# A graph layer on one Trainium2 core: one-hots of eight destination pairs with the pair as the innermost index

## The chip, the cores and the metric

The kernel runs on one core of one Trainium2 chip. The metric is device time in microseconds for one execution. Lower is better.

## The reference

The reference applies two graph layers to `x` (6250 nodes, 96 features) with 206250 directed edges. The edges come sorted by destination `dst`. Cut to what matters:

```python
h = jnp.maximum(_layernorm(x), 0.0)
m = h[src] + edge_attr                                   # layer 0: sum messages, then an MLP
aggr = jax.ops.segment_sum(m, dst, num_segments=N_NODES)
x = x + (1.0 + eps[0]) * h + relu(aggr @ W1 + b1) @ W2 + b2
h = jnp.maximum(_layernorm(x), 0.0)                      # layer 1: attention along the edges
q, k, v = h[dst] @ qW, h[src] @ kW, h[src] @ vW          # 4 heads of 24
exp_s = jnp.exp(jnp.clip(sum(q * k over a head), -10, 10))
w = exp_s / (segment_sum(exp_s, dst)[dst] + 1e-8)
x = x + (h + segment_sum(w * v, dst))
```

## The kernel before, in words

Nodes are padded to 49 tiles of 128 (`NT` = 49, `P` = 128). The kernel turns the edge list into a dense matrix that counts how many edges run between each two nodes. With that matrix both layers become matmuls. There are three stages:

1. `prelude` (lines 131 to 398): the layer norm of `x`, and the tables `codes` and `lanes`. A *pair* is two destinations that follow one another (`DW` = 2). All edges of one pair lie in one window of 128 edges, one edge to a partition. Column w of `codes` holds, for each edge of pair w, a number between 0 and 97 (source tile times two plus which of the two destinations, in a permuted order). Column w of `lanes` holds the source's place within its tile, 0 to 127. Both are f16.
2. `graph` (line 400 on): the edge loop, which this change touches. It goes over the 49 tiles of 128 destinations, 64 pairs each.
3. `attention` (line 1051 on): reads the counts back and does layer 1 densely, over 14 chunks of columns by 49 tiles.

**The edge loop.** All five engines run the same sequence of tiles, written out by `all_tiles`: two tiles to a turn of a hardware loop. Tile b has 16 half-groups `hg` of four pairs. DVE works in groups `gi` of eight pairs (`G` = 8), two half-groups each. In each tile:

- DVE makes two one-hots for a group. Line 738 compares the counting row `iota` (0 to 97 in the permuted order) with the eight codes, which gives `code_oh`. Line 740 compares `place` (0 to 127) with the eight lanes, which gives `lane_oh`. Both are f16 and have two buffers. In the kernel before, each is laid out pair first: `[pair, 98]` and `[pair, 128]`. So the second operand repeats one code along the innermost index.
- PE multiplies them (line 1006): per pair, `lane_oh` of that pair is the stationary operand (128 x 128) and `code_oh` of that pair the moving one (128 x 98). The result in `grp` counts edges by source. Four pairs fill one of the two halves of `grp`.
- ACT copies each half of `grp` into `slab` (line 902), a tile of counts with the sources on partitions.
- PE also takes the *slab of the tile before* through 13 batches of four source tiles (`turn`, lines 974 to 983): each source tile is multiplied with `hpart` into `acc` (line 978) and transposed into `tp` (line 981). ACT copies `tp` to `rowsT` (line 882) and, for every second batch, issues the store of the counts itself (line 887).
- `attrs` (line 985) sums the edge attributes with a one-hot that DVE makes in groups 0 and 4 (`dst_oh`, line 747).
- The *node steps* of the tile two before run in between: POOL adds four partial sums in three additions (lines 635, 637, 639), then PE, ACT and DVE do the MLP, the norm and the q, k, v products (`node_aT` in half-group 1, `node_hidden` in 3, `node_mlp` in 6, `node_h2T` in 11, `node_qkv` in 13). DVE runs `node_first` after group 4 and `node_second` after group 5. `node_second` waits for ACT's square root (line 854), which stands in half-group 10 of ACT's order.

The order on each engine is fixed by this code, and engines meet through semaphores. PE waits for a group's one-hots (`oh_ready`) at every even half-group, and for ACT's copy of the half-group two before (`slab_part`). DVE may be two groups ahead of PE (line 736 waits for `grp_ready` of the group two before). In half-group 1, PE first does the first batch of `turn` and then waits at `node_aT` for POOL's third addition.

```python
dve.tensor_tensor(code_oh[:, s, :, :], iota[:, :].unsqueeze(1).to_broadcast([P, G, CODE]),
                  codes[:, cols].unsqueeze(2).to_broadcast([P, G, CODE]), ALU.is_equal)
```

Of the kernel before, what the change touches and what calls it, by code (L numbers as in the profile page):

```python
# [21 lines left out]
F16 = mybir.dt.float16  # L22
# [5 lines left out]
P = 128  # L28
# [17 lines left out]
G = 8  # L46
# [3 lines left out]
CODE = DW * NT  # L50
# [52 lines left out]
def tools(nc, ctx):  # L103

    def sb(name, shape, dt):
        return ctx.enter_context(nc.sbuf_tensor(name, shape, dt))

    def ps(name, shape, dt=F32):
        return ctx.enter_context(nc.psum_tensor(name, shape, dt))

    def sem(name):
        return ctx.enter_context(nc.semaphore(name))

    return sb, ps, sem


def linker(eng, done):

    n = [0]

    def link(ins):
        n[0] += 1
        ins.then_inc(done, 1)
        eng.wait_ge(done, n[0])

    return link
# [274 lines left out]
def graph(nc, src, dst, attr, W1, b1, W2, b2, qW, kW, vW, h_d, xe_d, aggr_d, dstf_d, count_d, xh_d, q_d, hpart, codes,  # L401
# [3 lines left out]
    with ctx:  # L405
        sb, ps, sem = tools(nc, ctx)
# [4 lines left out]
        attr_w = sb("attr_w", [P, 2, CPT, CK, D], F32)  # L411
        dst_w = sb("dst_w", [P, 2, 2, CPT, CK], F32)
        rel = sb("rel", [P, 2, 2, CPT, CK], F32)
        code_oh = sb("code_oh", [P, 2, G, CODE], F16)
        lane_oh = sb("lane_oh", [P, 2, G, P], F16)
        dst_oh = sb("dst_oh", [P, 2, CPT, CK, CD], F32)
        iota_i = sb("iota_i", [P, CODE], I32)
        iota = sb("iota", [P, CODE], F16)
        place_i = sb("place_i", [P, P], I32)
        place = sb("place", [P, P], F16)  # L420
# [44 lines left out]
        grp = ps("grp", [P, 2, 512])  # L465
# [22 lines left out]
        def late(eng, s, value):  # L488

            if not (isinstance(value, int) and value <= 0):  # L490
                eng.wait_ge(s, value)
# [5 lines left out]
        def all_tiles(eng, tile):  # L497

            tile(0, 0, True, False, False)
            tile(1, 1, True, True, False)  # L500
            tile(2, 0, True, True, True)
            tile(3, 1, True, True, True)
            with eng.Fori(0, (NT - 5) // 2) as i:
                tile(2 * i + 4, 0, True, True, True)
                tile(2 * i + 5, 1, True, True, True)
            tile(NT - 1, 0, True, True, True)
            tile(NT, 1, False, True, True)
            tile(NT + 1, 0, False, False, True)
# [166 lines left out]
        def _(dve):  # L675
            link = linker(dve, set_done)
# [7 lines left out]
            dve.tensor_copy(seat[:, :], place_i[:, 0:CD])  # L684
            dve.tensor_copy(lane[:, :], lane_i[:, :])
            link(dve.tensor_copy(ident16[:, :], ident[:, :]))
            dve.wait_ge(spare_s, 1)
            dve.tensor_scalar(spare[:, 1:2], spare[:, 0:1], CLIP, None, ALU.mult).then_inc(spare_s, 1)

# [2 lines left out]
            def turn_weights():  # L692
                dve.wait_ge(w_in, 112)
                dve.tensor_scalar(wqk[:, 0, 2:4, :], wqk[:, 0, 2:4, :], -1.0, None, ALU.mult).then_inc(w_turned, 1)
# [36 lines left out]
            with dve.If(fast == 1):  # L731
                def tile(b, par, windows, turns, node):
                    for gi in range(NGT):
                        if windows:
                            g, s = b * NGT + gi, gi % 2
                            late(dve, grp_ready, 2 * g - 2)
                            cols = bass.ds(b * WT + gi * G, G)
                            dve.tensor_tensor(code_oh[:, s, :, :], iota[:, :].unsqueeze(1).to_broadcast([P, G, CODE]),  # L738
                                              codes[:, cols].unsqueeze(2).to_broadcast([P, G, CODE]), ALU.is_equal)
                            dve.tensor_tensor(lane_oh[:, s, :, :], place[:, :].unsqueeze(1).to_broadcast([P, G, P]),  # L740
                                              lanes[:, cols].unsqueeze(2).to_broadcast([P, G, P]),
                                              ALU.is_equal).then_inc(oh_ready, 1)
                            if gi % 4 == 0:
                                h = gi // 4
                                dve.wait_ge(rel_ready, 2 * b + h + 1)
                                late(dve, attr_done[h], b)
                                dve.tensor_tensor(dst_oh[:, h, :, :, :].rearrange("p w k d -> p (w k) d"),
                                                  seat[:, :].unsqueeze(1).to_broadcast([P, CPT * CK, CD]),
                                                  rel[:, par, h, :, :].rearrange("p w k -> p (w k)").unsqueeze(2)
                                                  .to_broadcast([P, CPT * CK, CD]), ALU.is_equal).then_inc(dst_ready, 1)  # L750
                            if isinstance(b, int) and b == 0 and gi == 0:
                                turn_weights()
                        if node and gi == 4:
                            node_first(b - 2)
                        if node and gi == 5:
                            node_second(b - 2)
                all_tiles(dve, tile)
# [181 lines left out]
        def _(pe):  # L939
# [32 lines left out]
            with pe.If(fast == 1):  # L972
                def turn(st, par, batch):

                    n = st * NBATCH + batch
                    late(pe, tp_used, n - 1)
                    for j, t in enumerate(tiles_of(batch)):
                        pe.matmul(acc[:, par, 0:3 * D], slab[:, par, t, :],  # L978
                                  hpart[:, t, :, :].rearrange("p a f -> p (a f)"),
                                  start=(t == 0), stop=(t == NT - 1), skip_group_check=True)  # L980
                        last = pe.matmul(tp[:, (par + batch) % 2, j * P:(j + 1) * P], slab[:, par, t, :], ident16[:, :],  # L981
                                         start=True, stop=True)
                    last.then_inc(tp_ready, 1)

                def attrs(b, par, h):
                    pe.wait_ge(dst_ready, 2 * b + h + 1)
                    pe.wait_ge(attr_in[h], 16 * CPT * b + 16 * CPT)
                    if h == 0:
                        late(pe, rows_ready, b - 1)
                    for k in range(CK):  # L990
                        for w in range(CPT):
                            last = pe.matmul(acc[CD * w:CD * w + CD, par, 3 * D:4 * D], dst_oh[:, h, w, k, :],
                                             attr_w[:, h, w, k, :], start=(h == 0 and k == 0), stop=(h == 1 and k == CK - 1),
                                             skip_group_check=True)
                    last.then_inc(attr_done[h], 1)

                def tile(b, par, windows, turns, node):
                    for hg in range(NH):
                        if windows:
                            s = hg // 2 % 2  # L1000
                            if hg % 2 == 0:
                                pe.wait_ge(oh_ready, b * NGT + hg // 2 + 1)
                            late(pe, slab_part, b * NH + hg - 1)
                            for w in range(HG):
                                i = hg % 2 * HG + w
                                last = pe.matmul(grp[:, hg % 2, w * CODE:(w + 1) * CODE], lane_oh[:, s, i, :],  # L1006
                                                 code_oh[:, s, i, :], start=True, stop=True)
                            last.then_inc(grp_ready, 1)
                            if hg == 5:
                                attrs(b, par, 0)  # L1010
                            elif hg == 13:
                                attrs(b, par, 1)
                        if turns and batch_at(hg) is not None:
                            if hg == 1:
                                pe.wait_ge(slab_part, b * NH)
                            turn(b - 1, 1 - par, batch_at(hg))
                        if node:
                            if hg == 1:
                                pe.wait_ge(aggr_s, b - 1)
                                node_aT(b - 2)  # L1020
                            elif hg == 3:
                                node_hidden(b - 2)
                            elif hg == 6:
                                node_mlp(b - 2)
                            elif hg == 11:
                                node_h2T(b - 2)
                            elif hg == 13:
                                node_qkv(b - 2)
                all_tiles(pe, tile)
# [290 lines left out]
```

## Time and profile before

| | |
|---|---|
| median of 3 runs | 3502.63 us (3501.26 to 3506.08) |
| the profiled execution's own time | 3502.81 us |
| its span in the trace | 3501.0 us |
| mean granted TensorE clock | 0.932 of full speed |
| edge loop, first to last PE work of tiles 0 to 48 | about 166 to 1490 us |
| busy over the span | PE 67%, DVE 85%, ACT 69%, POOL 48% |

Read it stage by stage. The share of DVE over the span is a mean of two stages, and DVE is at nine tenths or more of each slice only in the attention stage. In the edge loop it is at seven tenths, as is PE. So what a shorter DVE operation is worth there cannot be read from the busy times. It has to be read from the waits: in which place of a tile PE stands still, and what ends the standstill.

### The profile page before, as it was taken

Reading aid. Unit: us, or ns where it says so; the run is one execution under the profiler, and the core shown is the slowest. Engines: PE = TensorE matmul, PEld = TensorE weight load, DVE = VectorE, ACT = ScalarE, POOL = GpSimd, SP = SyncE. Lnnn points to the kernel's source line nnn. Section 1 sums busy time; section 2 is a strip of 40 time slices with the busy share of each in tenths; the row PEclk is TensorE's granted clock in tenths of the full one; section 3 lists DMA queues with packets and bytes.
Section 4 is the critical chain, followed back from the end, with each engine's and each line's share of the span. In section 5 each row is a group of like instructions: output and inputs, shape, how many; then the busy total and the mean of one; then the engine's idle time right before and its main releaser. Section 6 shows DMA issues by size and latency. Waiting matters only on the chain. (4 is left out here: it accounts for less than half of the span.)

```text
span 3501.0 us, 75545 instructions
## 1 busy us (share of the span) xinstructions
PE 2342.6 (67%) x23829; PEld 1118.3 (32%) x23829; DVE 2964.6 (85%) x3573; ACT 2411.1 (69%) x3937; POOL 1681.0 (48%) x1016
## 2 busy tenths in 40 slices
PE   0177777777777777766666666666666666666666
PEld 0155555555555555521111111111111111111111
DVE  5587777777777777669999999999999999999998
ACT  1255555555555555568888888888788888878887
POOL 4311111111111111147777777777677777777776
PEclk9688888888888888879999999999999999999999
DMA  5465555556555565533323323333233232323232
GB/s 158 104 201 192 205 197 194 194 192 207 194 197 190 195 208 191 181 106 85 86 83 87 87 85 84 84 87 86 81 86 89 83 86 84 91 82 85 84 89 61
DMA packets 326618, 451.59 MB, mean 129 GB/s; under 512 B 119859, under 2 KB 287611, under 8 KB 326373
## 3 DMA queue, kind: packets, MB, share of 16 engines
q1 hardware_dynamic: 267433, 283.20, 29.0%
q10 hardware_dynamic: 57340, 162.18, 11.8%
q0 software_dynamic: 1600, 3.24, 0.3%
q8 instruction: 117, 1.92, 0.2%
q14 instruction: 128, 1.05, 0.1%
HBM read 270.38 MB, written 178.12 MB: 128 GB/s over the span
## 5 line engine op out<-in xcount | busy, mean ns | idle before, releaser
L1239 POOL TENSOR_TENSOR wa<-wa,counts 128x896 f32<-128x896 f32 x686 | 1429.1, 2083 | 534.3 <-ACT wa L1219 534.3
L1153 PE MATMUL sca<-qb,kb 32*128 32x448 f32 x2744 | 712.6, 595 | 629.9 <-DVE wa L1287 610.0
L1256 DVE SCALAR_TENSOR_TENSOR wb<-scb,counts 128x896 f32<-128x896 f32 x686 | 749.1, 1092 | 72.9 <-issue 9.0
L902 ACT ACTIVATE slab<-grp 128x392 f16<-128x392 f32 x784 | 386.3, 503 | 582.1 <-PE grp L1006 551.9
L1287 DVE TENSOR_SCALAR wa<-sca 128x896 f32<-128x896 f32 x686 | 740.8, 1080 | 0.0
L1215 ACT ACTIVATE scb<-scb 128x896 f32<-128x896 f32 x686 | 618.8, 902 | 163.0 <-DVE scb L1282 162.9
L1153 PE MATMUL scb<-qb,kb 32*128 32x448 f32 x2744 | 712.6, 596 | 0.0
L1219 ACT ACTIVATE wa<-wa 128x896 f32<-128x896 f32 x686 | 652.8, 952 | 18.0
L1166 PE MATMUL acc<-wb,vb 128*32 128x448 f32 x2744 | 657.5, 558 | 2.5 <-POOL wa L1239 2.5
L1166 PE MATMUL acc<-wa,vb 128*32 128x448 f32 x2744 | 657.5, 558 | 0.0
L978 PE MATMUL acc<-hpart,slab 128*128 128x288 f16 x2401 | 584.4, 321 | 47.1 <-ACT rowsT L882 44.8
L1153 PEld LDWEIGHTS sca<-qb,kb 32*128 32x128 f32 x2744 | 208.2, 185 | 1181.5 <-DVE wa L1287 1145.2
L738 DVE TENSOR_TENSOR code_oh<-iota,codes 128x784 f16<-128x784 f16 x392 | 391.0, 998 | 184.0 <-PE grp L1006 177.7
L981 PE MATMUL tp<-ident,slab 128*128 128x128 f16 x2401 | 516.0, 238 | 0.0
L740 DVE TENSOR_TENSOR lane_oh<-place,lanes 128x1024 f16<-128x1024 f16 x392 | 486.8, 1242 | 0.0
L1211 ACT ACTIVATE scb<-scb 128x448 f32<-128x448 f32 x686 | 362.2, 528 | 160.2 <-PE scb L1153 160.0
L1006 PE MATMUL grp<-code_oh,lane_oh 128*128 128x98 f16 x3136 | 288.9, 222 | 268.2 <-DVE lane_oh L740 195.6
L1282 DVE TENSOR_SCALAR scb<-scb 128x448 f32<-128x448 f32 x686 | 433.7, 632 | 31.5 <-PE scb L1153 30.8
L624 POOL TENSOR_TENSOR rel<-dst_w,base 128x20 f32<-128x20 f32 x98 | 32.0, 347 | 731.4 <-DMA dst_w<-dstf_d 731.4
L882 ACT ACTIVATE rowsT<-tp 128x512 f32<-128x512 f32 (+1 forms) x637 | 365.2, 573 | 6.5 <-PE tp L981 6.0
L978 PEld LDWEIGHTS acc<-hpart,slab 128*128 128x128 f16 x2401 | 262.0, 109 | 155.1 <-ACT rowsT L882 67.1
L1006 PEld LDWEIGHTS grp<-code_oh,lane_oh 128*128 128x128 f16 x3136 | 206.5, 106 | 319.7 <-issue 138.5
(153 smaller groups left out, 1889.0 us busy)
## 6 DMA issues: line engine op xcount, KB each, us to landing
counts<-count_d SPq DMA_DIRECT2D x686, 224.0 KB, 2.5
count_d<-rowsT ACTq DMA_DIRECT2D x294, 512.0 KB, 3.5
attr_w<-in_edge_attr SPq DMA_DIRECT2D x392, 240.0 KB, 4.4
keys_d<-srct SPq DMA_DIRECT2D x1, 6875.0 KB
dst_w<-dstf_d SPq DMA_DIRECT2D x196, 5.0 KB, 3.6
count_d<-rowsT ACTq DMA_DIRECT2D x49, 64.0 KB, 4.5
q_d<-qt SPq DMA_DIRECT2D x49, 64.0 KB, 3.5
qb<-q_d SPq DMA_DIRECT2D x14, 224.0 KB, 2.6
```

Source lines behind the costliest of these rows:

```text
L740: dve.tensor_tensor(lane_oh[:, s, :, :], place[:, :].unsqueeze(1).to_broadcast([P, G, P]), lanes[:, cols].unsqueeze(2).to_broadcast([P, G, ...
L978: pe.matmul(acc[:, par, 0:3 * D], slab[:, par, t, :], hpart[:, t, :, :].rearrange("p a f -> p (a f)"), start=(t == 0), stop=(t == NT - 1), ...
L981: last = pe.matmul(tp[:, (par + batch) % 2, j * P:(j + 1) * P], slab[:, par, t, :], ident16[:, :], start=True, stop=True)
L1006: last = pe.matmul(grp[:, hg % 2, w * CODE:(w + 1) * CODE], lane_oh[:, s, i, :], code_oh[:, s, i, :], start=True, stop=True)
L1153: last = pe.matmul(bank, kb[32 * q:32 * q + 32, t * P:(t + 1) * P], qb[32 * q:32 * q + 32, par, :], start=True, stop=True)
L1166: last = pe.matmul(acc[32 * q:32 * q + 32, par, 0:CW], vb[:, t, q, :], w[:, ring(t), h, :], start=(t == 0), stop=(t == NT - 1))
L1215: act.activation(scb[:, (par + t) % 2, :, 0:CW], scb[:, (par + t) % 2, :, 0:CW], ACT.Exp, scale=-1.0).then_inc(exp_b, 1)
L1219: act.activation(wa[:, r, :, :], wa[:, r, :, :], ACT.Exp).then_inc(exp_a, 1)
L1239: pool.tensor_tensor(wa[:, r, :, :], wa[:, r, :, :], cnt[:, t % C, :].unsqueeze(1).to_broadcast([P, 2, CW]), ALU.mult).then_inc(w_a, 1)
L1256: dve.scalar_tensor_tensor(out=wb[:, ring(t), :, :], in0=scb[:, (par + t) % 2, :, 0:CW], scalar=REST_LO, in1=cnt[:, t % C, :].unsqueeze(1) ...
L1282: dve.tensor_scalar(scb[:, (par + t) % 2, 1, 0:CW], scb[:, (par + t) % 2, 1, 0:CW], 0.0, None, ALU.max).then_inc(relu_1, 1)
L1287: dve.tensor_scalar(wa[:, r, :, :], sca[:, :, 0:CW], CLIP, -CLIP, ALU.min, ALU.max).then_inc(clip_a, 1)
```

## The change

The two one-hots get the pair as the innermost index: `[98, pair]` and `[128, pair]`, eight f16 values in a row, 16 bytes. The counting rows are stored eight times over, once before the loop (`iota_g`, `place_g`), so that the first operand of the comparison is one dense run. The second operand is now the eight codes themselves, read in order and repeated 98 or 128 times. On PE the operands of a pair are then a column of these tiles: 128 weights and 98 moving columns that lie 16 bytes apart in each partition, where before they lay side by side.

```diff
-        code_oh = sb("code_oh", [P, 2, G, CODE], F16)
-        lane_oh = sb("lane_oh", [P, 2, G, P], F16)
+        code_oh = sb("code_oh", [P, 2, CODE, G], F16)
+        lane_oh = sb("lane_oh", [P, 2, P, G], F16)
+        iota_g = sb("iota_g", [P, CODE, G], F16)
+        place_g = sb("place_g", [P, P, G], F16)
...
             link(dve.tensor_copy(ident16[:, :], ident[:, :]))
+            link(dve.tensor_copy(iota_g[:, :, :], iota[:, :].unsqueeze(2).to_broadcast([P, CODE, G])))
+            link(dve.tensor_copy(place_g[:, :, :], place[:, :].unsqueeze(2).to_broadcast([P, P, G])))
...
-                            dve.tensor_tensor(code_oh[:, s, :, :], iota[:, :].unsqueeze(1).to_broadcast([P, G, CODE]),
-                                              codes[:, cols].unsqueeze(2).to_broadcast([P, G, CODE]), ALU.is_equal)
-                            dve.tensor_tensor(lane_oh[:, s, :, :], place[:, :].unsqueeze(1).to_broadcast([P, G, P]),
-                                              lanes[:, cols].unsqueeze(2).to_broadcast([P, G, P]),
+                            dve.tensor_tensor(code_oh[:, s, :, :], iota_g[:, :, :],
+                                              codes[:, cols].unsqueeze(1).to_broadcast([P, CODE, G]), ALU.is_equal)
+                            dve.tensor_tensor(lane_oh[:, s, :, :], place_g[:, :, :],
+                                              lanes[:, cols].unsqueeze(1).to_broadcast([P, P, G]),
                                               ALU.is_equal).then_inc(oh_ready, 1)
...
-                                last = pe.matmul(grp[:, hg % 2, w * CODE:(w + 1) * CODE], lane_oh[:, s, i, :],
-                                                 code_oh[:, s, i, :], start=True, stop=True)
+                                last = pe.matmul(grp[:, hg % 2, w * CODE:(w + 1) * CODE], lane_oh[:, s, :, i],
+                                                 code_oh[:, s, :, i], start=True, stop=True)
```

No instruction of the loop changes its place, and no wait is added or taken away there. DVE has two copies more, once, ahead of the loop.

## Rows read from the trace of the kernel before

**Rows 1.** Busy time of the stretch from tile 1 to tile 48.

```profile
core 0: us, PE busy (x) PEld busy (x) DVE busy (x) ACT busy (x) POOL busy (x), PEclk, DMA share, GB/s
182.18:1490.00 1307.82, 954.51 (x12488) 756.38 (x12489) 984.77 (x1332) 732.17 (x1819) 164.83 (x240) 0.88 0.57 196
```

**Rows 2.** Waits, 182.18 to 1490: waiter, awaited, us in total, times, longest.

```profile
DVE code_oh L738 <- PE grp L1006: 176.5, 100, 3.9
PE grp L1006 <- DVE lane_oh L740: 149.9, 141, 2.2
```

**Rows 3.** One-hots and their matmuls by source line, ns minimum/median/maximum.

```profile
L738 DVE TENSOR_TENSOR code_oh<-iota,codes x392: 960/974/4604, 149.3 to 1479.2; 128x784 f16<-128x784 f16 x196
L740 DVE TENSOR_TENSOR lane_oh<-place,lanes x392: 1209/1218/3719, 150.2 to 1480.0; 128x1024 f16<-128x1024 f16 x196
L1006 PE MATMUL grp<-code_oh,lane_oh x3136: 203/208/288, 166.3 to 1482.7; 128*128 128x98 f16 x196
```

**Rows 4.** Timeline of DVE in the prelude: start us, us, engine, line, operation.

```profile
121.55 0.42 DVE L379 TENSOR_SCALAR kpart<-krow 128x512 int32<-128x512 int32 x1
...
123.68 0.22 DVE L379 TENSOR_SCALAR kpart<-krow 128x128 int32<-128x128 int32 x1
```

**Rows 5.** Timeline of PE, one tile: half-groups 2, 4, 8, 9, 10, 12, 13, 14.

```profile
807.29 0.53 PE L1006 MATMUL grp<-code_oh,lane_oh 128*128 128x98 f16 x4
...
810.81 0.35 PE L1006 MATMUL grp<-code_oh,lane_oh 128*128 128x98 f16 x4
...
816.98 0.30 PE L978 MATMUL acc<-hpart,slab 128*128 128x288 f16 x1 [0.18 <-ACT rowsT L882]
...
818.64 0.30 PE L978 MATMUL acc<-hpart,slab 128*128 128x288 f16 x1 [0.59 <-ACT rowsT L882]
...
820.05 0.35 PE L1006 MATMUL grp<-code_oh,lane_oh 128*128 128x98 f16 x4 [0.52 <-DVE lane_oh L740]
...
824.61 0.35 PE L1006 MATMUL grp<-code_oh,lane_oh 128*128 128x98 f16 x4 [2.13 <-DVE lane_oh L740]
...
826.94 0.66 PE L968 MATMUL pn<-h2T,wqk 96*128 96x128 f32 x4
...
827.64 0.53 PE L1006 MATMUL grp<-code_oh,lane_oh 128*128 128x98 f16 x8
```

**Rows 6.** The same tile: DVE's groups 5 and 6 around `node_second`.

```profile
818.71 1.22 DVE L740 TENSOR_TENSOR lane_oh<-place,lanes 128x1024 f16<-128x1024 f16 x1
821.55 0.16 DVE L724 RECIPROCAL rstd<-rstd 128x1 f32<-128x1 f32 x1 [1.63 <-ACT rstd L854]
...
822.37 0.98 DVE L738 TENSOR_TENSOR code_oh<-iota,codes 128x784 f16<-128x784 f16 x1
823.26 1.22 DVE L740 TENSOR_TENSOR lane_oh<-place,lanes 128x1024 f16<-128x1024 f16 x1
```

**Rows 7.** The turn to the next tile, all engines, up to `node_aT` (line 947).

```profile
830.97 0.55 POOL L635 TENSOR_TENSOR aggr<-sums 128x96 f32<-128x96 f32 x1 [8.88 <-ACT sums L895]
...
831.23 1.13 DVE L738 TENSOR_TENSOR code_oh<-iota,codes 128x784 f16<-128x784 f16 x1
...
831.60 1.00 POOL L637 TENSOR_TENSOR aggr<-aggr,sums 128x96 f32<-128x96 f32 x1
...
832.28 1.40 DVE L740 TENSOR_TENSOR lane_oh<-place,lanes 128x1024 f16<-128x1024 f16 x1
832.68 1.25 POOL L639 TENSOR_TENSOR aggr<-aggr,sums 128x96 f32<-128x96 f32 x1
...
834.06 0.44 PE L947 MATMUL pn<-ident,aggr 128*96 128x128 f32 x1 [1.59 <-POOL aggr L639]
```

**Rows 8.** POOL's first addition in all tiles, ns minimum/median/maximum.

```profile
L635 POOL TENSOR_TENSOR aggr<-sums x48: 384/546/2592, 203.4 to 1485.4; 128x96 f32<-128x96 f32 x48
```

**Rows 9.** Timeline of tile 0: the wait for the first edge data, and a later group.

```profile
160.54 0.82 DVE L747 TENSOR_TENSOR dst_oh<-seat,rel 128x640 f32<-128x640 f32 x1 [9.13 <-POOL rel L624]
...
176.12 0.83 PE L1006 MATMUL grp<-code_oh,lane_oh 128*128 128x98 f16 x8 [1.92 <-DVE lane_oh L740]
```

## The prediction

> **What bounds the kernel now.** I read the stretches first, then the waits, then one tile on the timeline. The tiles 1 to 48 of the edge loop take 1308 us, 27.2 us a tile, and DVE is busy for 985 of them, PE for 955 [rows 1]. Neither is full, so each waits for the other or for a third. In the waits, DVE stood 176.5 us for PE before a new group, and PE stood 149.9 us for DVE's one-hots [rows 2]. The second number is what faster one-hots can give back at once: 3.1 us a tile.
>
> The timeline of one tile says where. PE runs half-groups 2 to 9 without a wait for DVE, stops 0.52 us before half-group 10 and 2.13 us before half-group 12 [rows 5]. Both stops lie where DVE's order mixes the one-hots with the node steps. Group 6 is made only after `node_second`, which DVE began at 821.55 when ACT's square root came. Its two one-hots began at 822.37, and PE went on at 824.61 [rows 5, 6].
>
> A third place is hidden in POOL. At the turn to the next tile PE waits for POOL's three additions, 1.59 us at `node_aT` [rows 7]. An addition takes 0.384 us at its shortest and 0.546 in the median [rows 8]. In the shown tile they take 0.55, 1.00 and 1.25 us, just while DVE makes the one-hots of group 2, which themselves take 1.13 and 1.40 us there, above their medians of 0.974 and 1.218 [rows 3, 7]. So the two slow each other, and POOL's last addition ends 0.25 us after DVE's last one-hot (833.93 against 833.68). The attention stage has none of the changed instructions; I leave it as it is.
>
> **The change part by part.**
>
> *DVE's one-hots.* 240 elements more cost 244 ns [rows 3], 1.02 ns an element. No row has a two-source operation at twice that. One-source operations with unit steps do it: 384 elements more cost 0.20 us, 0.52 ns each [rows 4]. So the new price lies between no gain and half the element time. I take the half, since all three operands are now 16 bits wide with an innermost step of one, where before one of them repeated a value. That saves 784 x 0.51 = 0.40 and 1024 x 0.51 = 0.52, together **0.92 us a group**, 361 us of DVE's busy time over 392 groups. Most of it lies beside PE's work and is worth nothing.
>
> The Trainium skill (VectorE: DVE Perf Modes, the perf-mode tier table) says the same of two-source operations: two elements a cycle for dense 16-bit operands and one otherwise. No run here shows it yet.
>
> *PE's operands.* 64 pairs a tile are now read in steps of 16 bytes. No row has a strided operand on PE. Four pairs take 0.35 us at the full clock, so with 0.208 us for the last one they follow each other every 46 ns. At the low clock they take 0.53 us, with 0.288 for the last: every 81 ns, one column in 0.83 ns [rows 3, 5]. The floor of the new price is 46 ns (nothing lost). As the ceiling I take the nearest row with wider reads, the four-byte matmuls of `node_qkv`: 0.66 us for four [rows 5], 0.31 us more a half-group. A gain is excluded, for the work is the same. I take the middle, 81 ns, as though a column came at half the rate: **+0.14 us a half-group** at the full clock, and nothing at the low clock, at which half-groups 2 and 3 run (0.53 us) [rows 5].
>
> *The two copies* (784 and 1024 elements, at most 1 and 1.2 us by rows 3) stand before the first group. After it DVE waits 9.13 us for the first edge data [rows 9], so they are hidden. Without that cover they cost 2.2 us once. No DMA, queue or wait is moved.
>
> *Walking the tile with these prices.*
> 1. Half-groups 4 to 7: PE is the bound, 4 x 0.14 = +0.56. Half-groups 8 and 9 add nothing, because PE waits 0.18 and 0.59 us for ACT there [rows 5] and their 0.14 goes into that.
> 2. Half-group 10: PE was ready 0.52 before 820.05, at 819.53; now at 820.09. The one-hots ended at 819.93 [rows 6], now 0.92 earlier and 0.42 later (the MLP product waits for the matmuls of half-groups 4 to 6), at 819.43. So PE starts at +0.04, and its four pairs bring ACT's square root to +0.18. What is late next is PE itself, no longer DVE.
> 3. Half-group 12: group 6 follows the square root, so +0.18 - 0.92 = -0.74. PE still waits there, so the 0.14 of half-group 11 is free.
> 4. Half-groups 12, 13 and 14: +0.42, in all -0.32. Half-groups 15, 0 and 1 lie beside ACT's chain at the turn of the tile.
> 5. The turn: DVE's group 2 takes about 1.5 us where it took 2.45 (831.23 to 833.68). POOL has 3 x 0.384 = 1.15 us to do, of which it did 0.26 before DVE began, 0.64 while DVE ran and 0.25 after it. At that rate it does 0.40 in the new 1.5 us, and the other 0.49 after 832.75, to 833.24: **-0.7** against 833.93. PE has been waiting since 832.47 (834.06 - 1.59), so it follows.
>
> Together -1.02 us a tile. Tiles 2 to 48 have node steps and one-hots (48 first additions [rows 8], the last of them for a tile without one-hots): 47 x -1.02 = -48. Tile 0, in which PE waits up to 1.92 us for a group [rows 9], and tile 1 give some 4 more. The sum is -52 against the profiled execution's 3502.8 us, which is the median of the runs (3502.6) to 0.2 us: **3451 us**.
>
> Without a price on PE the same walk gives -0.52 at half-group 10, -0.92 at group 6, -0.7 at the turn: -2.14 x 47 = -101, with tiles 0 and 1 -106: 3397. The Trainium skill speaks against the change here (SBUF — State Buffer, the paragraph on cachelines): SBUF has lines of 16 bytes, an access needs at least two hits in a line for the full rate, and each step to a new line pays. The new operands have one hit in a line. The page gives no figure, and no row here shows a stride; by the rule alone the sum would be above 3397 by an unknown amount.
>
> **The rivals.**
> - *Strides cost PE nothing*: 3397, as above. No row speaks for or against it; it is the end that lies at what the same matmuls do now.
> - *PE becomes the bound and loses more than DVE gave* (slower). The place is half-groups 4 to 7, 10 and 12 to 14: eight half-groups a tile in which PE ends the wait. Each further 0.15 us there costs 8 x 0.15 = 1.2 us a tile, more than the gain of 1.02. So it decides from about 0.27 us a half-group, some 115 ns a pair against 46. At the ceiling, +0.31: 8 x 0.17 = +1.36 on -1.02, and 0.3 for half-groups 2 and 3, +0.65 x 47 = +31: 3533. It would be so if the weights, 128 of them 16 bytes apart, came at one in 0.83 ns or worse and could no longer hide behind 98 columns. The skill's rule on lines (SBUF — State Buffer) is what would make it so, for weights and columns alike. Nothing in the trace speaks against it.
> - *DVE gets no faster*: the second operand repeats a run of eight, and if that keeps one element a cycle, only PE's price is left. The walk gives +0.42 at half-group 10 (the MLP is later), +0.56 at group 6 and +0.98 in all, 47 x 0.98 = +46: 3549; with free strides, no change.
> - *DVE was the bound everywhere*: -361 us, 3142. DVE's 176.5 us of waiting for PE [rows 2] speak against it. I give it nothing.
>
> **How the numbers follow.** The forecast (half time on DVE, 60 to 105 ns a pair on PE) gets 0.42, free strides 0.28, PE's loss 0.16, a price near the break-even 0.05, DVE unchanged 0.09. About 0.2% (7 us) is what a measurement of this kernel can tell from no change. Faster than that: 0.42 + 0.28 = 0.70. Within it: the break-even and a part of DVE unchanged, 0.06. Slower: 0.24. The range takes in free strides and most of PE's loss: 3390 to 3535. The likeliest case alone, 60 to 105 ns a pair, runs by the walk (8 half-groups a tile) from 3420 to 3490.
>
> **What would show it.** The one-hots at about 575 and 700 ns. Four pairs at the full clock at about 0.5 us; 0.35 means free strides, 0.65 the loss. PE's wait before half-group 10 gone, the one before half-group 12 near 1.1 us (2.13 - 0.92 - 0.14). POOL's second and third additions shorter, PE's wait at `node_aT` near 0.9. The attention stage as long as before. I am wrong if the one-hots keep their times, if PE's waits for them go and the tile does not shorten, or if the loop shortens by over 110 us.

## The result, and the profile after

The changed kernel takes **3579.66 us** (median of 4 runs, 3579.09 to 3583.36) against 3502.36 for the kernel before (4 runs). The ratio is 1.0225, 95% interval 1.0212 to 1.0237: 77 us slower, where 3451 was forecast. It lies outside the range.

First the stretches of the changed kernel, with the columns of [rows 1]: tiles 1 to 48, then attention.

```profile
182.00:1566.00 1384.00, 1279.98 (x12455) 991.50 (x12454) 634.40 (x1331) 754.58 (x1811) 83.70 (x235) 0.91 0.54 185
1566.00:3577.00 2011.00, 1362.42 (x11178) 345.87 (x11177) 1879.18 (x2134) 1648.08 (x2096) 1445.41 (x708) 0.98 0.30 86
```

The loop takes 1384 us where it took 1308 [rows 1]. DVE is busy for 634 us of it instead of 985, PE for 1280 instead of 955. The attention stage takes 2011 us in both kernels (3501 - 1490 before). So the whole difference is in the loop, and PE is now busy for 92% of it.

Now the lines of the changed operations, as in [rows 3] (ns minimum/median/maximum).

```profile
L742 DVE TENSOR_TENSOR code_oh<-iota_g,codes x392: 557/568/4604, 150.8 to 1562.0; 128x784 f16<-128x784 f16 x196
L744 DVE TENSOR_TENSOR lane_oh<-place_g,lanes x392: 681/685/4128, 151.3 to 1562.4; 128x1024 f16<-128x1024 f16 x196
L1010 PE MATMUL grp<-code_oh,lane_oh x3136: 336/357/385, 166.4 to 1567.5; 128*128 128x98 f16 x196
```

DVE did what was forecast: 568 and 685 ns where the text expected about 575 and 700. 240 elements more cost 117 ns, 0.49 each, against 1.02 before. A matmul went from 208 to 357 ns.

The waits of the loop show who now waits (columns as in [rows 2]).

```profile
DVE code_oh L742 <- PE grp L1010: 473.1, 242, 3.3
PE grp L1010 <- DVE lane_oh L744: 54.4, 47, 1.2
PE pn L951 <- POOL aggr L641: 1.0, 2, 0.5
```

DVE's wait for PE rose from 176.5 to 473.1 us. PE's wait for the one-hots fell from 149.9 to 54.4, once a tile. PE no longer waits for POOL at the turn of the tile.

PE's timeline of one tile, half-groups 10, 11 and 12, answers to [rows 5].

```profile
803.87 0.88 PE L1010 MATMUL grp<-code_oh,lane_oh 128*128 128x98 f16 x4
805.30 0.87 PE L1010 MATMUL grp<-code_oh,lane_oh 128*128 128x98 f16 x4
808.19 0.92 PE L1010 MATMUL grp<-code_oh,lane_oh 128*128 128x98 f16 x4 [1.19 <-DVE lane_oh L744]
```

Four pairs take 0.87 us where they took 0.35. With 0.357 for the last, they follow each other every 171 ns; the forecast had 81, and its ceiling was +0.31 us for four. No wait stands before half-group 10, and one of 1.19 us before half-group 12 (forecast: near 1.1). That match is luck: with the measured price the text's own sum, 2.13 - 0.92 - 0.50, gives 0.71.

### The profile page after: what moved, and what is told of

Read it like the earlier page. It is cut to its first block and busy times, and to the rows that moved or that the text cites. A ratio compares the mean times of both kernels' runs of the same rounds, so it can differ in the third digit from the quotient of the medians.

```text
span 3577.6 us, 75547 instructions
## 1 busy us (share of the span) xinstructions
PE 2671.4 (75%) x23829; PEld 1359.1 (38%) x23829; DVE 2609.8 (73%) x3575; ACT 2437.0 (68%) x3937; POOL 1599.1 (45%) x1016
## 5 line engine op out<-in xcount | busy, mean ns | idle before, releaser
L1010 PE MATMUL grp<-code_oh,lane_oh 128*128 128x98 f16 x3136 | 679.9, 356 | 143.8 <-DVE lane_oh L744 95.1
L742 DVE TENSOR_TENSOR code_oh<-iota_g,codes 128x784 f16<-128x784 f16 x392 | 230.8, 589 | 484.7 <-PE grp L1010 478.4
L982 PE MATMUL acc<-hpart,slab 128*128 128x288 f16 x2401 | 572.9, 316 | 1.9 <-ACT slab L906 1.6
L985 PE MATMUL tp<-ident,slab 128*128 128x128 f16 x2401 | 503.2, 234 | 0.0
L1010 PEld LDWEIGHTS grp<-code_oh,lane_oh 128*128 128x128 f16 x3136 | 403.4, 148 | 242.0 <-ACT slab L906 78.1
L626 POOL TENSOR_TENSOR rel<-dst_w,base 128x20 f32<-128x20 f32 x98 | 20.8, 233 | 776.2 <-DMA dst_w<-dstf_d 776.2
L744 DVE TENSOR_TENSOR lane_oh<-place_g,lanes 128x1024 f16<-128x1024 f16 x392 | 280.5, 716 | 0.0
```

The costliest lines, as they stand in the source:

```text
L982: pe.matmul(acc[:, par, 0:3 * D], slab[:, par, t, :], hpart[:, t, :, :].rearrange("p a f -> p (a f)"), start=(t == 0), stop=(t == NT - 1), ...
```

## The experiments

**Which operand costs.** Two kernels in which only one of the two tiles has the pair innermost. The other is made and read as before. The diffs here and below show the lines that matter, against the changed kernel where nothing else is said. For the moving operand alone:

```diff
-        lane_oh = sb("lane_oh", [P, 2, P, G], F16)
+        lane_oh = sb("lane_oh", [P, 2, G, P], F16)
...
-                                last = pe.matmul(grp[:, hg % 2, w * CODE:(w + 1) * CODE], lane_oh[:, s, :, i],
+                                last = pe.matmul(grp[:, hg % 2, w * CODE:(w + 1) * CODE], lane_oh[:, s, i, :],
                                                  code_oh[:, s, :, i], start=True, stop=True)
```

> Only code_oh, the moving operand, has the pair innermost; lane_oh is laid out and made as in the kernel before. In the changed kernel four pairs took 0.87 us, 171 ns from one to the next, where the kernel before had 46. Theory A (the stride of the moving columns costs): still about 171 ns a pair, code_oh at 0.57 us, lane_oh at 1.22, and a time of 3580 to 3610. Theory B (the stride of the weights costs): about 46 ns a pair, and the 0.40 us a group that code_oh saves gives 3440 to 3480.

And for the weights alone:

```diff
-        code_oh = sb("code_oh", [P, 2, CODE, G], F16)
+        code_oh = sb("code_oh", [P, 2, G, CODE], F16)
...
-                                                 code_oh[:, s, :, i], start=True, stop=True)
+                                                 code_oh[:, s, i, :], start=True, stop=True)
```

> Only lane_oh, the stationary operand, has the pair innermost; code_oh as in the kernel before. Theory A (moving columns): about 46 ns a pair, lane_oh at 0.69 us, code_oh at 0.97, and 3430 to 3470. Theory B (weights): about 171 ns a pair and 3580 to 3610. If both operands cost, both this run and the one with the moving operand alone lie between 46 and 171 ns.

They take 3667.64 and 3490.11 us (one run each), beside 3502.87 for the kernel before. A group of four on PE's timeline (start us, us, operation), with the moving operand alone:

```profile
807.04 0.86 PE L1008 MATMUL grp<-code_oh,lane_oh 128*128 128x98 f16 x4
```

The same with the weights alone:

```profile
806.42 0.40 PE L1008 MATMUL grp<-code_oh,lane_oh 128*128 128x98 f16 x4
```

The last of the four takes 0.354 us (median) in the first and 0.226 in the second. So it is (0.86 - 0.354) / 3 = 169 ns a pair with the moving columns 16 bytes apart, and (0.40 - 0.226) / 3 = 58 ns with the weights so. The moving operand is the cause; the weights cost 12 ns over the 46 of before. Theory A had the cause right and both times too low: the first lies 58 us above its range, the second 20. The first is taken up under the price alone. Why the second is late was not tested; its loop ran at a granted clock of 0.85.

**How the price grows with the step.** The same one-hots with four and with two pairs innermost, and the matching slices on PE:

```diff
-        code_oh = sb("code_oh", [P, 2, CODE, G], F16)
+        code_oh = sb("code_oh", [P, 2, G // 2, CODE, 2], F16)
...
-                            dve.tensor_tensor(code_oh[:, s, :, :], iota_g[:, :, :],
-                                              codes[:, cols].unsqueeze(1).to_broadcast([P, CODE, G]), ALU.is_equal)
+                            dve.tensor_tensor(code_oh[:, s, :, :, :], iota_g[:, :, :, :],
+                                              codes[:, cols].rearrange("p (h k) -> p h k", k=2).unsqueeze(2)
+                                              .to_broadcast([P, G // 2, CODE, 2]), ALU.is_equal)
...
-                                                 code_oh[:, s, :, i], start=True, stop=True)
+                                                 code_oh[:, s, i // 2, :, i % 2], start=True, stop=True)
```

> Four pairs innermost instead of eight, in both operands: PE's steps are 8 bytes, and the one-hots keep their fast form with runs of four. Theory L (two hits in a 16-byte line give the full rate, one does not): 46 ns a pair and about 3397, the walk of the prediction without a price on PE (3380 to 3420). Theory S (the price grows with the step, 171 ns at 16 bytes): about 85 ns a pair and 3440 to 3470. Theory N (any step but one costs in full): 171 ns and about 3580.

> Two pairs innermost, in both operands: PE's steps are 4 bytes, the one-hots have runs of two. Theories L and S: 46 ns a pair, one-hots at 0.57 and 0.69 us, and about 3397 (3380 to 3420). Theory N: 171 ns and about 3580. If runs of two are too short for the fast form on DVE, the one-hots are at 0.97 and 1.22 us and the time is that of the kernel before, 3502.

With four innermost it takes 3448.66 us (3432.04 to 3469.65), ratio 0.983, 0.9787 to 0.9874. With two it takes **3404.30** (3398.86 to 3406.17), ratio 0.9721, 0.9705 to 0.9737. A group of four on PE's timeline at the full clock, with four innermost:

```profile
821.14 0.53 PE L1012 MATMUL grp<-code_oh,lane_oh 128*128 128x98 f16 x4
```

And with two innermost:

```profile
815.97 0.35 PE L1012 MATMUL grp<-code_oh,lane_oh 128*128 128x98 f16 x4
```

The last of the four takes 0.270 and 0.209 us, which gives 87 ns a pair at 8 bytes and 47 at 4. By the price, theory S was right, and L and N fell. The time of the first says less, for its four runs spread over 38 us. A last run has the moving columns 32 bytes apart (DVE fills the first eight of 16 values) and the weights 4:

```diff
+        code_oh = sb("code_oh", [P, 2, CODE, 2 * G], F16)
+        lane_oh = sb("lane_oh", [P, 2, G // 2, P, 2], F16)
```

> The moving operand with a step of 32 bytes (the tile padded to 16 values a row), the weights with two pairs innermost, 4 bytes, where they cost nothing. If the price follows the bytes from the first to the last column (46, 86 and 171 ns at 4, 8 and 16 bytes): 340 ns a pair and 3850 or more. If it stops growing once each column lies in a line of its own: 171 ns and about 3600 to 3670.

It took 3576.45 us (one run). Four of its pairs on PE's timeline:

```profile
808.54 0.88 PE L1011 MATMUL grp<-code_oh,lane_oh 128*128 128x98 f16 x4
```

With 0.358 for the last that is 174 ns, the same as at 16 bytes, so the price does not grow from 16 to 32. The time came out below the 3600 to 3670 expected and equal to the changed kernel's, whose weights are 16 bytes apart. So behind columns that slow the weights' own step costs nothing that can be seen; the moving operand alone, with dense weights, had 169 ns against 171.

**Is it the reading alone?** The changed kernel, with PE's reads dense:

```diff
-                                last = pe.matmul(grp[:, hg % 2, w * CODE:(w + 1) * CODE], lane_oh[:, s, :, i],
-                                                 code_oh[:, s, :, i], start=True, stop=True)
+                                last = pe.matmul(grp[:, hg % 2, w * CODE:(w + 1) * CODE],
+                                                 lane_oh[:, s, i * P // G:(i + 1) * P // G, :].rearrange("p a g -> p (a g)"),
+                                                 code_oh[:, s, :, :].rearrange("p a g -> p (a g)")[:, i * CODE:(i + 1) * CODE],
+                                                 start=True, stop=True)
```

> The changed kernel in all but PE's two operands: each matmul of the one-hots reads 128 weights and 98 columns that lie side by side in the new tiles, not every eighth value. So the counts are not those of the graph: this leaves out the picking of a pair and keeps DVE's new one-hots as they are. Theory (all of the loss is the stride that PE reads with): 46 ns a pair, one-hots at 0.57 and 0.69 us, and the time of the kernel with two pairs innermost, 3395 to 3412. Rival (the new one-hots disturb PE in another way): 3560 or more.

It takes 3400.78 us (3400.13 to 3402.77), ratio 0.9714, 0.9698 to 0.973, with 208 ns a matmul, as the theory expected. Every instruction of DVE is that of the changed kernel. So the step with which PE reads costs the changed kernel 179 us, and without it the change would gain 101.

**The price on PE alone.** Two attempts. The first fills the new tiles by the old comparison, `lane_oh` likewise:

```diff
+                            dve.tensor_tensor(code_oh[:, s, :, :].rearrange("p c g -> p g c"), iota[:, :].unsqueeze(1).to_broadcast([P, G, CODE]),
+                                              codes[:, cols].unsqueeze(2).to_broadcast([P, G, CODE]), ALU.is_equal)
```

> The new tiles, with the pair innermost, read by PE as in the changed kernel, but filled by the comparison of the kernel before (the repeated code innermost, written with steps of 16 bytes). It has the price on PE without the gain on DVE. One-hots at 0.97 and 1.22 us or above, 171 ns a pair. Theory (the gain on DVE is real also where PE is slow): the walk's 0.92 us before half-group 12 and up to 1.0 us at the turn come back, 47 x 0.9 to 47 x 1.9 on 3580, so 3620 to 3670, and more if the granted clock falls. Rival (with PE as the bound the faster one-hots are worth nothing): 3580.

It takes 5644.94 us, ratio 1.6122 (1.609 to 1.6154). This settles nothing, because DVE itself became slow. Its lines from 190 us on:

```profile
L738 DVE TENSOR_TENSOR code_oh<-iota,codes x387: 3630/3900/3992, 193.9 to 3618.7; 128x784 f16<-128x784 f16 x194
L740 DVE TENSOR_TENSOR lane_oh<-place,lanes x388: 4881/4922/5028, 188.4 to 3622.2; 128x1024 f16<-128x1024 f16 x194
```

Written in steps of 16 bytes, the same comparison takes four times as long: 240 elements more cost 1022 ns, 4.3 each, against 1.02 before. The second attempt leaves DVE as before, and PE reads the *old* tiles in steps of 16 bytes, the weights in the same way as the columns shown (against the kernel before):

```diff
-                                                 code_oh[:, s, i, :], start=True, stop=True)
+                                                 code_oh[:, s, :, :].rearrange("p g c -> p (g c)")
+                                                 .rearrange("p (c g) -> p c g", g=G)[:, :, i], start=True, stop=True)
```

> The kernel before, its one-hots and all, but PE reads both operands in steps of 16 bytes out of the old tiles (every eighth value of the eight pairs' one-hots, so the counts are not those of the graph). It has the price on PE alone, without the gain on DVE. One-hots at 0.97 and 1.22 us, 171 ns a pair. Walk of the prediction with +0.50 us a half-group: +2.3 at half-group 10, +0.5, no gain at group 6, +1.5 in half-groups 12 to 14 and 0.8 in 2 and 3, 5.1 less what PE now waits for POOL (1.6), 3.5 x 47 = 165: 3640 to 3690. Rival (with PE as the bound the faster one-hots are worth nothing): 3580.

It takes 3747.28 us (two runs), ratio 1.0703, 1.0672 to 1.0734. The price alone is 246 us, and the faster one-hots gave 168 of them back in the changed kernel. So the rival that they are worth nothing there fell, and the walk's 165 was too small by 81. Some 27 us of that are PE's wait for POOL, which the walk took as gone: 22.3 us in 39 waits are left, 0.57 a tile. Another part shows in the granted clock, the last number but two in a row of stretches. The price alone:

```profile
182.00:1740.00 1558.00, 1388.23 (x12522) 1070.08 (x12515) 996.47 (x1334) 760.16 (x1824) 109.17 (x238) 0.84 0.48 165
```

The moving operand alone, most of its loop and then two stretches around half-group 12 of one tile:

```profile
182.00:1560.00 1378.00, 1252.61 (x11697) 905.20 (x11696) 792.25 (x1253) 708.17 (x1705) 80.31 (x223) 0.84 0.51 176
...
812.00:814.00 2.00, 0.70 (x5) 0.48 (x6) 2.00 (x4) 0.00 (x0) 0.00 (x0) 1.00 0.63 260
814.00:816.00 2.00, 2.00 (x13) 1.37 (x11) 0.78 (x1) 1.14 (x3) 0.00 (x0) 0.53 0.01 2
```

Both run the loop at 0.84 of the full clock, where the changed kernel has 0.91 and the kernel before 0.88 [rows 1]. In both, PE stands longer before half-group 12, and shortly after it the clock falls from 2.4 to 1.2 GHz, here at about 814, after a wait of 1.72 us for the one-hots (1.95 with the price alone). In the tiles looked at that is a second fall, beside the one at the turn. In the changed kernel (1.19 us of waiting) it does not fall there. What this second fall costs was not measured by itself.

**The turn of the tile.** The kernel before with one wait more, and the kernel with two pairs innermost with the same wait:

```diff
                             late(dve, grp_ready, 2 * g - 2)
+                            if node and gi == 2:
+                                dve.wait_ge(aggr_s, b - 1)
```

> The kernel before with one wait more on DVE: the one-hots of group 2 start only after POOL's third addition. It tests whether DVE's one-hots hold up POOL there. Theory: three additions of about 0.39 us (before 0.55, 1.00 and 1.25), PE's 1.6 us of waiting ahead of line 947 nearly gone, group 2 still ready in time for half-group 4, 47 x 1.5 = 70 us, so 3425 to 3445. Rival (the additions are slow for another reason, or something else is late next): 3495 or more; DVE's delay alone would make it slower than 3502.

> The kernel with two pairs innermost (3404) and the same wait of DVE's group 2 for POOL's third addition. There the additions take 0.39, 0.59 and 0.71 us and PE waits 0.5 us ahead of node_aT in the tile looked at. Theory: additions of 0.39 us, 47 x 0.5 = 24 us less, 3375 to 3390. Rival (what the wait gives at the turn, it takes by a later group 2): 3404 or more.

The first takes 3413.95 us (3413.40 to 3415.26), ratio 0.9751, 0.9735 to 0.9767. The second takes **3332.72** (3332.25 to 3333.28), ratio 0.9518, 0.9502 to 0.9534. POOL's three additions in the first, by source line:

```profile
L635 POOL TENSOR_TENSOR aggr<-sums x49: 385/390/925, 204.1 to 1425.0; 128x96 f32<-128x96 f32 x49
L637 POOL TENSOR_TENSOR aggr<-aggr,sums x49: 385/386/1247, 204.6 to 1425.5; 128x96 f32<-128x96 f32 x49
L639 POOL TENSOR_TENSOR aggr<-aggr,sums x49: 385/386/387, 206.0 to 1425.9; 128x96 f32<-128x96 f32 x49
```

The stretch of tiles 1 to 48 in the first (columns of [rows 1]):

```profile
182.00:1406.00 1224.00, 923.37 (x12453) 740.39 (x12452) 974.16 (x1332) 727.28 (x1809) 87.34 (x236) 0.93 0.61 209
```

In the second the stretch takes 1133 us, at 0.93 too. PE's wait for POOL at `node_aT`, in the kernel before (182.18 to 1490) and in the first (182 to 1380):

```profile
PE pn L947 <- POOL aggr L639: 84.9, 48, 2.4
PE pn L949 <- POOL aggr L639: 30.6, 45, 1.6
```

The additions fall to 0.39 us each, from 0.55, 1.00 and 1.25 [rows 7], which are also the medians of the kernel before. That POOL was held up by DVE's one-hots is shown: only their start was moved. The gain, 88 us, is more than the 70 expected, and 3333 is better than the 3375 to 3390 expected: both times lie below their ranges, and the mechanism is right with its size too small. PE's wait for POOL went from 1.77 to 0.68 us a tile, which is 51 of the 88. It was expected nearly gone. Both loops have a granted clock of 0.93, where the kernel before has 0.88 and that with two innermost 0.90. Between 400 and 640 us, TensorE is at 1.2 GHz for about 6.8 us at every turn of the kernel before. With the wait only every second turn has such a stretch, of about 3.4 us, and a second one of that length follows the wait before half-group 12 just ahead of that turn. So the shorter standstill at the turn goes with half the time at 1.2 GHz. How much of the surplus is the clock's was not measured by itself.

## Why the prediction was wrong

*DVE's one-hots.* Right: 0.94 us saved a group (974 + 1218 - 568 - 685 ns), forecast 0.92. The Trainium skill's tier table (VectorE: DVE Perf Modes), with twice the rate for a two-source operation on dense 16-bit operands, is borne out by the lines of the changed operations: 0.49 ns an element against 1.02.

*PE's operands.* **This is the step that failed**, by its size. The text took +0.14 us a half-group, with a ceiling of +0.31, and put the break-even at 0.27. Measured: 4 x (171 - 46) = +0.50. The rival "PE becomes the bound and loses more than DVE gave" is what happened. It named the weights as the likely cause, and that was wrong too: it is the moving columns (169 ns a pair with these alone, 58 with the weights alone). Two choices were poor. The half rate was taken from the low clock, a row that shows no strided read at all. The four-byte matmuls were taken as the ceiling, though they bound a wider read, not a strided one. With no row of the kind there was no ceiling, and the range should have said so.

*The walk with the measured price.* Half-groups 4 to 7 give +2.0 and half-group 8 +0.3, so half-group 10 starts at -0.5 + 2.3 = +1.8. Its own pairs make it +2.3, group 6 takes 0.9 off, and half-groups 12 to 14 add 1.5: +2.9. At the low clock four pairs take 0.91 us (half-group 2 at 818.11 us, in a stretch with a granted clock of 0.50; 0.53 before), +0.8 for half-groups 2 and 3, where the text had nothing: +3.7. At the turn PE waited 1.6 us for POOL in the shown tile (1.77 in the mean of 48 waits, which would give +1.9) and now does not at all: +2.1, against the text's -0.7 for that term. From the starts of the `node_aT` matmul, in the kernel before and the changed one, a tile takes (1504.2 - 206.4) / 48 = 27.04 us and (1586.9 - 209.3) / 48 = 28.70. By source line, before:

```profile
L947 PE MATMUL pn<-ident,aggr x49: 442/443/450, 206.4 to 1504.2; 128*96 128x128 f32 x49
```

And in the changed kernel:

```profile
L951 PE MATMUL pn<-ident,aggr x49: 414/421/448, 209.3 to 1586.9; 128*96 128x128 f32 x49
```

So +1.66 was measured. The walk is 0.4 us a tile too long. The granted clock, 0.91 against 0.88, goes that way, but what it is worth was not measured.

*Free strides.* The walk without a price on PE gave 3397; the dense reads measured 3401, two pairs innermost 3404. So the other terms together had the right size. One by one they had not. With two innermost, PE gets back about 1.0 us a tile at the turn, not 0.7: 0.5 of its wait for POOL (84.9 us in 48 waits before, 62.3 in 49 now), and a wait of 0.49 for the one-hots that the text does not have. [rows 2] counts 141 such waits, three a tile, and the third is at 828.66, before half-group 0 of the next tile. Against that, PE waits 0.45 us a tile longer for ACT's copies of `grp` (93.8 us, 72.3 before). So it is partly luck that the sum comes so near.

*The turn.* The mechanism was right and is shown by the added wait. Its size depends on who is late: -0.7 was the text's number. With PE slow and the one-hots fast, as in the changed kernel, the wait vanishes (1.77 us a tile less). With PE as slow and the old one-hots, 0.57 us of it are left.

*The Trainium skill's rule on lines* (SBUF — State Buffer, the paragraph on cachelines), that an access needs two hits in a line for the full rate, spoke against the change, and rightly. Its threshold does not hold for PE's moving columns. By it, two hits in a line of 16 bytes suffice, so that steps of 8 bytes should be free; they cost 87 ns against 46, and only 4 bytes were free. The prediction passed over the same paragraph's count of what can be stepped over for free, 8 two-byte values, by which this change would have cost nothing; it measured 171 ns.

## What to carry to other kernels

A tile has a writer and a reader, and a layout that halves the writer's time can cost the reader more. Keep the moving f16 columns of a matmul side by side or at most 4 bytes apart, and give DVE's 16-bit comparison its run of unit steps with just two values innermost: that kept both gains (3404 us). When an engine that is off the path is slow, look at what runs beside it: a later start of one group's one-hots was worth about as much as halving the time of all (88 and 98 us), and both together gave 3333 us against 3502.

## What the runs showed of the hardware

- Moving columns of f16 by the step between them, 98 columns at the full clock, ns from one matmul to the next: 46 at 2 bytes (side by side), 47 at 4, 87 at 8, 171 at 16, 174 at 32. The weights had the same step, except in the last run, where theirs was 4 bytes. With dense weights it is 169 at 16. Weights in steps of 16 bytes behind dense columns: 58.
- The price of columns in steps of 16 bytes does not scale with the granted clock: four pairs at 16 bytes take 0.87 us at the full clock and 0.91 at the low one.
- DVE reading a dense run and writing in steps of 16 bytes: 3.90 us for 784 f16 elements and 4.92 for 1024, against 0.97 and 1.22 with dense writes.
- DVE's two-source comparisons and POOL's additions slow each other: 0.39 us for an addition alone, up to 2.59 beside them [rows 8], and 1.40 for a comparison of 1.22 [rows 7].
- A standstill of 2.13 us before half-group 12 leaves TensorE at 2.4 GHz in the kernel before. With the added wait the same standstill is followed by 1.2 GHz in every second tile (it ends at 530.75 us, and the clock falls at about 532) and not in the others (506.13 us). One of 1.72 us with slow matmuls around it is followed by 1.2 GHz too. So slow matmuls are not what decides; what does stayed open.
